# Order of VectorE's work at the end of an attention group: the fifth tile before the first sum

## The edit

VectorE's `qv(4)`, three instructions on the fifth tile, is moved up by two steps: it now comes directly behind `qv(3)`, ahead of the first sum with its reciprocal and of the small reduction of the keys' sums. Nothing is added or left out.

```diff
@@ -1501,12 +1501,12 @@
                     early((2,))
                 kt_lo(n, 1)
                 qv(3)
+                qv(4)
                 q_sum(0)
 
                 v.wait_ge(S["ke"], 4 * n + 4)
                 v.wait_ge(S["k_sum"], 2 * n + 2)
                 v.tensor_reduce(KS[:, :], KSG[:, :, :], AX, ALU.add).then_inc(S["k_sum"], 1)
-                qv(4)
                 q_sum(1)
```

## What the kernel has to compute

```python
def _linear_attn(x, Wq, Wk, Wv, Wo, bo):
    split = lambda t: t.reshape(b, n, HEADS, DH).transpose(0, 2, 1, 3)   # 8 heads of 32
    q = softmax(split(x @ Wq) * scale, axis=-1)      # over the 32 features of a head
    k = softmax(split(x @ Wk) * scale, axis=-2)      # over all nodes
    v = split(x @ Wv)
    context = einsum('bhnd,bhne->bhde', k, v)
    out = einsum('bhnd,bhde->bhne', q, context)
    ...
    return out @ Wo + bo
```

## Where the time went without the edit

| | |
|---|---|
| median of three runs | 1806.85 us |
| profiled execution | 1800.86 us |
| its span | 1799.1 us |
| PE busy | 1528.1 us (85%) |
| DVE busy | 1238.7 us (69%) |
| ACT busy | 962.8 us (54%) |
| POOL busy | 718.0 us (40%) |
| share of the chain that ended last | PE 57%, DVE 18%, issue 9%, ACT 9%, POOL 3% |
| mean granted TensorE clock | 0.95 |

### Profiler output for the unedited kernel

The page is one execution under the profiler, slowest core; times in us unless marked ns, Lnnn a source line. Parts: engine busy times, 40 slices in busy tenths (PEclk is TensorE's granted clock), DMA queues, the critical chain, the costliest instruction groups (busy, mean ns, idle before and its releaser), DMA issues.

```text
span 1799.1 us, 40968 instructions
## 1 busy us (share of the span) xinstructions
PE 1528.1 (85%) x11587; PEld 1243.7 (69%) x11587; DVE 1238.7 (69%) x3658; ACT 962.8 (54%) x2263; POOL 718.0 (40%) x805
## 2 busy tenths in 40 slices
PE   0487899988699998969999886999898678999998
PEld 0265688866488876648888565888765566777777
DVE  6888677759877766967775797776554575555555
ACT  6664466645356664545665454555547534444444
POOL 4354466616356651626764253666331130000000
PEclk9998899999899999979999998999998758999999
DMA  4211233311123320203332020388722210000000
GB/s 119 77 55 47 55 88 86 85 30 58 32 75 84 89 79 18 61 26 86 92 88 74 24 68 22 87 78 76 67 73 59 62 57 1 15 2 12 14 15 15
DMA packets 66830, 101.17 MB, mean 56 GB/s; under 512 B 28284, under 2 KB 47762, under 8 KB 66706
## 3 DMA queue, kind: packets, MB, share of 16 engines
q0 software_dynamic: 23424, 63.99, 16.3%
q1 hardware_dynamic: 43282, 35.69, 7.6%
HBM read 93.24 MB, written 6.40 MB: 55 GB/s over the span
## 4 chain that ended last, share of the span: by engine, by line
PE 57%; DVE 18%; issue 9%; ACT 9%; POOL 3%; DVEq 2%; DMA 1%; ACTq 0%; SPq 0%; POOLq 0%
PE TM L561 21%; PE FFP L561 21%; PE TM L637 5%; PE FFP L791 2%; PE PT L553 2%; ACT PT L962 2%; DVE HID L1424 2%; ACT FT L960 1%; POOL KV L448 1%; ACT HID L1032 1%; DVE QS L1469 1%; DVE QSUM L1477 1%; DVE KMX L1440 1%; PE PT L613 1%; DVE X L1518 1%
## 5 line engine op out<-in xcount | busy, mean ns | idle before, releaser
L448 POOL DMA_INDIRECT KV<-xn_hl,IDXR x488 | 471.3, 966 | 282.0 <-issue 134.8
L561 PE MATMUL FFP<-FT,WBs 128*128 (+2 forms) x1920 | 286.2, 301 | 7.4 <-DVE FT L1652 6.2
L561 PE MATMUL TM<-WBs,HID 128*125 128x256 f16 x2400 | 279.9, 275 | 12.0 <-DVE X L1518 12.0
L561 PEld LDWEIGHTS TM<-WBs,HID 128*125 128x125 f16 x2400 | 266.5, 138 | 16.6 <-issue 13.7
L561 PEld LDWEIGHTS FFP<-FT,WBs 128*128 128x128 f16 x1920 | 188.2, 99 | 83.7 <-DVE FT L1652 7.7
L1081 ACT ACTIVATE HID<-FFP,PRM 128x375 f16<-128x375 f32 x320 | 168.5, 527 | 123.5 <-PE FFP L561 123.4
L960 ACT ACTIVATE FT<-PT,PRM 128x250 f32 (+3 forms) x216 | 120.2, 556 | 161.5 <-PE PT L553 161.4
L1538 DVE TENSOR_TENSOR HID<-FFP,HID 128x375 f16<-128x375 f32 x320 | 144.9, 480 | 38.6 <-ACT FFP L1083 38.2
L1211 ACT ACTIVATE HID<-FFP,EB 128x375 f16<-128x375 f32 (+1 forms) x160 | 83.9, 524 | 147.8 <-PE FFP L561 147.8
L1083 ACT ACTIVATE FFP<-FFP,PRM 128x375 f32<-128x375 f32 x320 | 159.8, 499 | 0.0
L561 PE MATMUL TM<-WAs,FT 128*125 128x512 f16 x600 | 148.2, 390 | 12.7 <-DVE QS L1469 12.0
(11 more groups left out here) (229 smaller groups left out, 2682.2 us busy)
## 6 DMA issues: line engine op xcount, KB each, us to landing
STB<-in_wb SPq DMA_DIRECT2D x20, 410.0 KB
KV<-xn_hl,IDXR POOLq DMA_INDIRECT x488
STA<-in_wa SPq DMA_DIRECT2D x25, 205.0 KB
WBs<-in_mw SPq DMA_DIRECT2D x5, 819.5 KB, 4.4
X<-in_x SPq DMA_DIRECT2D x5, 560.0 KB
xn_hl<-KV SPq DMA_DIRECT2D x5, 560.0 KB
QS<-in_x SPq DMA_DIRECT2D x5, 560.0 KB
out<-X SPq DMA_DIRECT2D x5, 560.0 KB
```

Source lines behind the costliest of these rows:

```text
L448: pool.indirect_dma_start(out=GAT[:, r, c, :], out_offset=None, in_=a["xn_hl"], in_offset=bass.IndirectOffsetOnAxis(ap=IDXR[:, r, 2 * c:2 ...
L561: last = pe.matmul(out, lhs(x, k), rhs(y, k), start=(k == 0 and s == 0), stop=(not more and k == chunks - 1 and s == len(PASSES) - 1))
```

## Timing with the edit

Faster: a run takes 1.1% less time than it did.

The changed kernel takes 1787.89 us (median of four runs, 1786.46 to 1788.86) against 1808.14 us of the kernel before (four runs). The ratio is 0.9893, with a 95% interval from 0.9867 to 0.9920: about 1.1% faster.

The account below looks back on a forecast made before the run. No engine was taken as full in attention: VectorE's order and waits set the pace for 20 groups. Between +10 - 2 and 0 - 2 us, the likeliest was 4 us above 1806.85 us: 1811 us, range 1801 to 1820 us.

Parts of the forecast that it names:

- VectorE's chain to the next key maximum: In each attention group: ends 0.1 us earlier, as a wait for ScalarE's copy replaces the 0.48 us wait.
- come to its weight split about 0.75 us later: GpSimd in each group: multiplications start at about 455.9 instead of 454.45 us, so its split comes 0.75 us later.
- the copy is held up by GpSimd: VectorE's small copy ahead of the context sum: median 1721 ns over 20 groups, taken as held by the weight split.
- If it is still caught: Case where VectorE's copy still waits for the later split: 12 to 16 groups lose 0.75 us, 9 to 12 us.
- If VectorE slips ahead of the split: Case where VectorE's copy starts before GpSimd's later split: the groups lose about nothing.
- the earlier context: At a layer's end, TensorE's 2.42 us wait for the fifth tile: some 0.5 us come back, four times, 2 us.

## Afterwards

### Why the prediction was wrong

The main cause of the gain is that the change shifted GpSimd against VectorE, so that GpSimd's long weight-split step of 1.74 us no longer held VectorE's steps ahead of the context sum and at each layer's end. In the kernel before, that step began 0.02 to 0.05 us ahead of a copy of 128 x 2 elements in 12 of 20 groups, the last three of each layer's five (the copy took 1.71 to 1.75 us), and 0.07 us ahead of a step at the end of each of the four layers (1.94 us). With VectorE's old order kept and one multiplication of 32 columns (0.2 us) added to GpSimd, so that the split began 0.2 us later, the kernel took 1782.59 us against 1803.73 us: the whole gain without the change.

What VectorE's new order is worth by itself is small. With the split cut to 8 of 820 columns, the old and the new order took 1781.73 and 1779.45 us (both with a one-time zeroing at the start, by which the first layer began 6.8 and 9.9 us later), and an attention part in the middle layers 84.4 and 83.9 us: some 0.45 us a layer.

Point by point:

- That VectorE's chain to the next key maximum would end only 0.1 us earlier, since the wait of 0.48 us for an exponential would be replaced by one for ScalarE's copy, was right: the new wait is 0.37 us, the chain 0.11 us shorter.
- That GpSimd would start its multiplications later, run all five in one piece, and come to its weight split about 0.75 us later, was right: against VectorE's key maximum the split stood 0.8 us later.
- That the copy is held up by GpSimd and stands ahead of the context sum that releases TensorE was right as well, and was the core of the matter.
- The step that failed was the price of this shift: "If it is still caught, 12 to 16 groups lose 0.75 us"; "If VectorE slips ahead of the split, they lose about nothing". VectorE did slip ahead with the copy, and that is a gain. The forecast took the hold-up of before as given and only asked whether it would grow. In the last three groups of a layer a freed copy is worth about 1.0 us: 16.3 us against 15.2 us with the small multiplication added, and 16.18 against 15.20 us within one execution of the changed order in which GpSimd's multiplications covered fewer heads, so that the copy was held in one group of each layer only. The changed kernel keeps 0.65 us of it, since the split's first step now holds another step, which takes 0.85 us instead of 0.16, ahead of the context sum; with that first step cut to 8 columns these groups take 15.2 us. The second group of a layer, whose copy was free before, pays for it: its interval grew from 14.9 to 15.6 us, of which 0.5 us goes when the first step is cut (15.1 us).
- Why the same hold-up costs less behind the context sum: VectorE still waits for the long split step (its scaling takes 1.71 us), but TensorE's turning of the queries and ScalarE's copy of them now run beside that wait. Before, they came after it: TensorE waited 0.86 us for the context sum, and VectorE then 0.41 us for ScalarE once more.
- At a layer's end the forecast gave 0.5 us for the earlier context. The trace gives 3.3 us: 0.95 us for the context and its sum (1.92 us less behind the first sum, which stands 0.97 us later), and 2.35 us behind it, which the forecast did not have at all. There the held step fell from 1.94 to 0.47 us, and in three layers TensorE's next six products took 0.82 us instead of 1.49, at a granted clock of 1.00 instead of 0.50. TensorE had stood still for 2.65 us shortly before these products in the kernel before, and for 0.89 us after the change.
- The sum by these rows: a layer loses 0.97 us at its first sum, gains 1.25 us in its four groups, 1.92 and 2.35 us at its end, 4.55 us in all. Four layers give 18.2 us; the attention parts measured 17.8 us less, against a difference of 20.25 us between the medians. The rest was not traced to a cause. The forecast was 4 us more.

Not every shift helps. With the old order and a split later by about 0.8 us the kernel took 1799.65 us against 1802.79 us, no clear difference: groups fell to 15.7 us, but the context at the end of three layers ran at a granted clock of 0.52 to 0.54 and took 3.2 to 3.4 us instead of 1.85. With the old order and a split later by about 1.75 us (GpSimd waits for both sums) it took 1815.67 us against 1803.48 us: other steps of VectorE stood beside GpSimd's, TensorE waited 2.12 us in every group but the first of each layer, and in eight of these 16 groups it ran at a granted clock of 0.50 to 0.54 behind that wait; those groups took 1.5 us longer than the others. So the place of the split is the main cause of the gain measured here, and not the only thing that such a shift moves.

Rows show how such a hold-up looks: a step of 128 x 2 elements takes 0.16 us alone and up to 1.75 us beside GpSimd, and then ends within 0.03 us of the end of GpSimd's instruction. The Trainium skill, page "SBUF — State Buffer", section "SBUF: two separate sides", has the rule for it: VectorE and GpSimd share a pair of ports under "an **exclusive lock**, not a bandwidth split", taken by whichever starts first, for the whole instruction. The traces agree on both sides: the copy that began 0.02 us late waited the 1.74 us out, and where a VectorE step began 0.12 us ahead, at a layer's end with the small multiplication added, GpSimd's long step took 1.91 us instead of 1.74. Starts less than 0.01 us apart do not tell which comes first: copies that the trace puts up to 0.006 us behind the long step passed. Nor was it by luck that the small multiplication freed every copy: with it GpSimd's first split step held a VectorE step for 0.1 to 0.3 us, both ended together, and the copy then began 0.04 us ahead of the long step in all 16 groups of the loop. The page has the rule for VectorE steps in a two-port mode or with two SBUF inputs; here the context sum, with one input in PSUM, took 0.49 us beside the split and was not held.

### What to carry to other kernels

When a tiny VectorE step has a duration many times its minimum, look at what GpSimd runs at that moment: if both end together, the step is held, and its time is a matter of which of the two starts first, by hundredths of a microsecond. Price a change that shifts GpSimd by which VectorE steps will stand beside its long instructions afterwards, with the freed ones on the credit side, and ask for each held step whether other engines wait behind it, and at which clock TensorE goes on after such a wait. Before a gain is put down to a new order, shift the other engine alone by a fraction of a microsecond in the old one.

### What the runs showed of the hardware that was not expected

TensorE's wait ahead of the last context of a layer can cost twice. In the old order it stood still for 2.42 us there. In the profile before, the context behind it then ran at a granted clock of 1.00 (1.85 us), in all four layers. In the run with GpSimd held back by about 0.8 us, the same wait was followed by a granted clock of 0.52 to 0.54, near the lower level of 1.2 GHz, in three of four layers, and the context took 3.2 to 3.4 us. In the changed kernel the wait is 1.68 us, and the context took 1.85 us in every layer. Over the five profiles of the old order (waits of 2.42 to 2.59 us) the context ran in part at the lower level in seven of 20 layers, over the five of the new order (1.68 us) in none of 20. What decides between the two outcomes of the same wait was not tried.
